# A transformer block with a mixture of experts: the order of eight groups' work in the middle stage

## The diff under test

Pipeline steps are finer: each group's chain now takes some 55 steps, every piece of an engine's work has a step of its own, groups are 17 steps apart, and the attention of groups 4 to 7 has its own offsets. The shared expert is taken out of the groups' chain and runs in twenty half pieces from step 126 on, which is one step before group 7's second feed-forward product; its results stay in SBUF, so `sh`, its stores and its loads are gone. The affine step behind the second normalisation and a residual addition move from POOL to DVE. The other residual (the first normalisation's output with gain and bias) is turned with the feed-forward input, biased by ACT and added by PE through a product with the identity in the accumulation, where DVE did it in three operations. The router's products use the bank `pKV` instead of two others. Four pairs of buffers get other places. In the first loop, five of the eight experts' weights are split into high and low halves at tiles 5 to 9 from the first load, and three at tiles 11, 13 and 15 from a second load, instead of eight from second loads spread over the loop.

```diff
-        STAGGER, FIRST, STAGES = 2, 5, 29
-        SHARED = 23
-        def pipeline(stage):
-            for step in range(STAGGER * (NG - 1) + STAGES - FIRST):
-                for n in range(NG):
-                    if 0 <= step - STAGGER * n + FIRST < STAGES:
-                        stage(n, n % GB, step - STAGGER * n + FIRST)
+        STAGGER = 17
+        LATE, PACE, STEPS = 6, 3, 184
+        SHARED = [126, 132, 138, 144, 150, 156, 162, 168, 174, 180]
+        def pipeline(attend, stage, shared):
+            for s in range(STEPS):
+                for n in range(NG):
+                    stage(n, s - STAGGER * n)
+                for n in range(GB, NG):
+                    attend(n, s - STAGGER * (n - GB) - LATE)
+                for m in range(NG + 2):
+                    for h in range(2):
+                        if s == SHARED[m] + h * PACE:
+                            shared(m, h)
...
 # POOL
-                if k == 10:
-                    affine(n, s_no[2], NY[n % 2], NY[n % 2], rows_s[:, 3, :], rows_s[:, 4, :], s_n2g, s_y2)
-                if k == 12:
-                    pool.wait_ge(s_no[3], n + 1)
-                    eng.tensor_tensor(row(X, n), row(X, n), NY[n % 2], ALU.add).then_inc(s_x1, 1)
-                if k == 20:
-                    pool.wait_ge(s_cpy, n + 1)
-                    hold(s_slot, n + 1, at=5 + g)
-                    scatter_rows(g, 0)
-                    scatter_rows(g, 1)
-                if k == 21:
-                    scatter_rows(g, 2)
-                    scatter_rows(g, 3)
+            def stage(n, k):
+                if k == 15:
+                    rstd(2, n)
+                    neg_mean(2, n)
+                if k == 27:
+                    rstd(3, n)
+                    neg_mean(3, n)
+                if k == 30:
+                    rstd(4, n)
+                if 45 <= k < 45 + 3 * T and (k - 45) % 3 == 0:
+                    send(n, (k - 45) // 3)
...
 # PE
+            def down(n):
+                pe.wait_ge(s_x1t, 2 * n + 2)
+                wait(pe, s_no[2], n)
+                for t in range(T):
+                    nc.tensor.matmul(pQKV[:, t * P:(t + 1) * P], X2T[:, t * P:(t + 1) * P], ident[:],
+                                     start=(t == 0), stop=False, skip_group_check=True)
+                pe.wait_ge(s_ge, (n + 1) * FC)
+                for t in range(T):
+                    for c in range(FC):
+                        m = nc.tensor.matmul(pQKV[:, t * P:(t + 1) * P], HT[:, c, t * P:(t + 1) * P], w2_s[:, c, :],
+                                             start=False, stop=(t == T - 1 and c == FC - 1), skip_group_check=True)
+                m.then_inc(s_dn, 1)
+            def shared_up(m, h):
+                pe.wait_ge(s_xfl, m + 1)
+                for c in (2 * h, 2 * h + 1):
+                    pe.wait_ge(*((s_ss1, m * EC + c - 1) if m * EC + c >= 2 else (s_r1, NG)))
+                    three(pF[c % 2][:], [v[:, 0, c * P:(c + 1) * P] for v in (E1H, E1L)],
+                          [XFHS[m], XFLS[m]]).then_inc(s_su, 1)
+            def shared_down(m, h):
+                if h == 0:
+                    pe.wait_ge(*((s_sh, m) if m else (s_r1, NG)))
+                    pe.wait_ge(s_w2, 16)
+                    pe.wait_ge(s_ss1, (m + 1) * EC)
+                for t in (2 * h, 2 * h + 1):
+                    for c in range(EC):
+                        s = nc.tensor.matmul(pPQ[:, t * P:(t + 1) * P], HS[m % 2][c][:, t * P:(t + 1) * P],
+                                             E2[:, 0, c, :], start=(c == 0), stop=(c == EC - 1))
+                if h:
+                    s.then_inc(s_sd, 1)
+            def shared(m, h):
+                if 1 <= m <= NG:
+                    shared_down(m - 1, h)
+                if 0 <= m < NG:
+                    shared_up(m, h)
+            def attend(n, k):     # k == 0: num_den, 1: turn_den, 5: turn_recip, 7: attn_out
+            def stage(n, k):      # k == 0: turn_n1, 2: up, 8: down, 31: turn_xf, 36: logits, 41: count_rows
...
 # ACT
+            def x1_turned(n):
+                wait(act, s_up, n * FC)
+                act.wait_ge(s_nT, n + 1)
+                A(X1T, pT[:], ACT.Identity, scale=cols_s[:, 0:1], bias=cols_s[:, 1:2]).then_inc(s_x1t, 1)
+                wait(act, s_dn, n)
+                A(X2T, pT[:], ACT.Identity, scale=cols_s[:, 0:1], bias=b12[:]).then_inc(s_x1t, 1)
+            def shared_out(m):
+                act.wait_ge(s_sd, m + 1)
+                A(SUM[m], pPQ[:], ACT.Copy).then_inc(s_sh, 1)
-                if k == SHARED + 5:
-                    act.wait_ge(s_sh, n + 1)
-                    act.dma_start(sh[n].rearrange("p (c f) -> p c f", c=CH), SH[n % 2]).then_inc(s_shst[n % 2], 16)
+            def stage(n, k):      # k == 0: x1_turned, 2: gelu, 17: norm2, 23: norm3, 32: copy_row, 33: xf_turned, 40: tanh_gap
...
 # DVE
-                if k == 6:
-                    dve.wait_ge(s_no[1], n + 1)
-                    x2, n1 = (u.rearrange("p (t d) -> p t d", t=T) for u in (XN[:, n], N1))
-                    v.tensor_tensor(x2, n1, rows_s[:, 0, :]..., ALU.mult).then_inc(s_n1g, 1)
-                    v.tensor_tensor(x2, x2, b12[:]..., ALU.add).then_inc(s_x2, 1)
-                if k == 9:
-                    v.tensor_tensor(R2, pQKV[:], XN[:, n], ALU.add).then_inc(s_r2, 1)
+            def affine_stats3(n):
+                dve.wait_ge(s_no[2], n + 1)
+                y = NY[n % 2].rearrange("p (t d) -> p t d", t=T)
+                v.tensor_tensor(y, y, rows_s[:, 0, :].unsqueeze(1).to_broadcast([P, T, D]), ALU.mult).then_inc(s_n2g, 1)
+                dve.wait_ge(s_n2g, n + 1)
+                v.tensor_tensor(y, y, rows_s[:, 1, :].unsqueeze(1).to_broadcast([P, T, D]), ALU.add).then_inc(s_y2, 1)
+                hold(s_y2, n + 1, at=3)
+                stats(3, n, NY[n % 2])
+            def add_stats4(n):
+                dve.wait_ge(s_no[3], n + 1)
+                v.tensor_tensor(row(X, n), row(X, n), NY[n % 2], ALU.add).then_inc(s_x1, 1)
+                hold(s_x1, n + 1, at=4)
+                stats(4, n, row(X, n))
+            def stage(n, k):      # k == 1: norm1, 13: stats2, 19: affine_stats3, 25: add_stats4, 28: norm4,
+                                  # 34: xf_lo, 38: choose, 41: place
```

More of the change, by code:

```diff
@@ L77, with build @@
 assert SPARE % (2 * P) == 0 and E // B <= FC and HID == GW
[L80 removed]
+def build(nc, xs, ys, x, wqkv, wqkT, omT, wo, cols, rows, w1, w2, ew1T, ew2T, gwT, out):
     x_v = x.rearrange("b (g p t) d -> (b g) p (t d)", p=P, t=T)
@@ L148, in build @@
         MID = sb("MID", [P, 5, GW])
-        N1, R2 = (MID[:, i, :] for i in range(1, 3))
+        N1, X2T = (MID[:, i, :] for i in range(1, 3))
         NY = [MID[:, 3, :], MID[:, 4, :]]
@@ L180, in build @@
         jb = sb("jb", [P, NBLK])
[L182 to L185, removed]
+        IND, INB = (HT[:, i, 0:NBLK * E].rearrange("p (j e) -> p j e", e=E) for i in range(2))
+        GTK = HT[:, 2, 0:E * NK].rearrange("p (e k) -> p e k", e=E)
+        CEM = HT[:, 3, 0:E * E].rearrange("p (a e) -> p a e", a=E)
         EJ = sb("EJ", [P, NBLK])
@@ L244, in build @@
         s_w, s_ew1, s_w2 = sem("weights_loaded"), sem("expert_w1_loaded"), sem("expert_w2_loaded")
-        s_stage = [sem(f"staged{i}") for i in range(E // B)]
+        s_stage = [sem(f"staged{i}") for i in range(STAGED)]
         s_const, s_prep_p, s_prep_v, s_prep_a = (
@@ L366, in _ @@
                              SPR[:, g * n // P:(g + 1) * n // P]).then_inc(s_spare, 16)
[L367 to L375, removed]
+            sp.wait_ge(s_batch, 1)
+            for m in range(STAGED):
+                w = ew1T[:, m + 1:m + 2, :].rearrange("p e h -> p (e h)")
+                sp.dma_start(W1S[:, m, :], w).then_inc(s_stage[m], 16)
             sp.wait_ge(s_fil, 4)
@@ L562, in _ @@
             zero_rows(SPR, 1, [[n, 2], [1, n // P]], RESULTS + E * BW, n // P)
-            for g in range(2, GB + 3):
-                rstd(0, g)
+            for n in range(2, GB + 3):
+                rstd(0, n)
             rstd(1, 0)
             rstd(0, NG - 1)
-            for g in range(1, GB):
-                rstd(1, g)
-            pipeline(stage)
+            for n in range(1, GB):
+                rstd(1, n)
+            def attend(n, k):
+                if k == 11:
+                    rstd(1, n)
+            def stage(n, k):
[7 more added lines that the diff above has]
+                    rstd(4, n)
+                if k == 31 and n == NG - 1:
+                    pool.wait_ge(s_num, 2 * NG)
+                    zero_rows(FIL, 3, [[BW, E], [1, 2]], RESULTS, 2)
+                if 45 <= k < 45 + 3 * T and (k - 45) % 3 == 0:
+                    send(n, (k - 45) // 3)
+            pipeline(attend, stage, lambda m, h: None)
             eng.memset(held[:, 2:3], 0.0).then_inc(s_take, 1)
@@ L714, in num_den @@
             def num_den(n):
+                if n % GB == 0:
+                    pe.wait_ge(s_dsc, n // GB + 1)
+                if n <= GB:
```

(221 more changed lines are left out.)

277 lines of the change are left out of this document (69 added, 208 removed).

## The program it belongs to

```python
x = x + layernorm(attn_block(layernorm(x)))     # x: 2 x 2048 x 128
x = x + layernorm(moe(layernorm(x)))

# attn_block: linear attention with random features, then a feed-forward
h = performer_attn(x, wq, wk, wv, wo, omega)    # 16 heads of 8, 32 features
x = layernorm(x + h) * ln1_g + ln1_b
h2 = gelu(x @ w1 + b1) @ w2 + b2                # 128 -> 512 -> 128
x = layernorm(x + h2) * ln2_g + ln2_b

# moe: 8 experts, the best 2 of each token, and a shared expert
shared = silu(x @ shared_w1.T) @ shared_w2.T    # 128 -> 512 -> 128
gates, idx = top_k(x @ gate_w.T, 2); gates = softmax(gates)
out = shared + sum_of_selected(gates * (silu(x @ w1_e.T) @ w2_e.T))
```

## Baseline

| | us |
|---|---|
| median of 3 runs | 607.22 (605.96 to 607.52) |
| profiled execution | 607.33 |
| its span | 605.6 |
| PE busy | 459.0 |
| PE weight load (PEld) busy | 354.4 |
| DVE busy | 296.1 |
| ACT busy | 260.7 |
| POOL busy | 273.2 |

### One profiled run, no edit

The page is one execution under the profiler, slowest core; times in us unless marked ns, Lnnn a source line. Parts: engine busy times, 40 slices in busy tenths (PEclk is TensorE's granted clock), DMA queues, the critical chain, the costliest instruction groups (busy, mean ns, idle before and its releaser), DMA issues.

```text
span 605.6 us, 10616 instructions
## 1 busy us (share of the span) xinstructions
PE 459.0 (76%) x3392; PEld 354.4 (59%) x3392; DVE 296.1 (49%) x1258; ACT 260.7 (43%) x540; POOL 273.2 (45%) x408
## 2 busy tenths in 40 slices
PE   4699999999979998689424755597999999996000
PEld 2477766667655666466213543376998888886000
DVE  6887785786571577995444402301222222221273
ACT  2654544444544466554542312333444444442043
POOL 7200000110001366678888875500656555566593
PEclk9999999999999999899758877787999999999555
DMA  8910000000000000001010221345222222221631
GB/s 293 324 69 18 17 21 1 2 1 1 2 0 1 1 2 1 1 2 36 18 37 27 64 71 53 117 122 168 64 73 77 82 72 74 73 62 44 233 124 69
DMA packets 23221, 38.09 MB, mean 63 GB/s; under 512 B 4384, under 2 KB 14880, under 8 KB 22912
## 3 DMA queue, kind: packets, MB, share of 16 engines
q1 hardware_dynamic: 13248, 23.78, 12.1%
q0 software_dynamic: 4544, 9.45, 4.7%
q10 hardware_dynamic: 5376, 4.20, 2.1%
HBM read 21.74 MB, written 15.66 MB: 62 GB/s over the span
## 4 chain that ended last, share of the span: by engine, by line
PE 55%; POOL 16%; DVE 9%; another core or an unknown queue 6%; issue 6%; ACT 5%; DMA 2%; POOLq 0%; DVEq 0%; ACTq 0%; SPq 0%
PE pPK L613 6%; PE pPQ L895 6%; POOL xs L505 5%; PE pPK L611 3%; PE pF L611 3%; PE pPK L612 3%; PE pKV L688 3%; PE pF L613 3%; PE pF L612 3%; PE pQKV L811 2%; PE pPK L804 2%; POOL rs L449 2%; PE pQKV L857 2%; PE pF L717 2%
## 5 line engine op out<-in xcount | busy, mean ns | idle before, releaser
L578 POOL DMA_INDIRECT ys<-MID,PQT x78 | 76.0, 974 | 24.3 <-issue 24.3
L445 POOL TENSOR_TENSOR ve<-mv,eps 128x4 f32<-128x4 f32 x40 | 8.1, 203 | 165.2 <-DVE mv L1117 165.0
L505 POOL DMA_INDIRECT xs<-PL,SLOT x64 | 63.0, 984 | 19.7 <-issue 19.7
L611 PE MATMUL pPK<-XFH,E1H 128*128 128x512 f16 x32 | 15.3, 478 | 51.5 <-ACT HT L1041 28.0
L1424 DVE TENSOR_SCALAR MID<-pPQ,PQT 128x128 f32<-128x128 f32 x38 | 11.6, 347 | 84.1 <-remote 75.8
L449 POOL TENSOR_TENSOR rs<-ve,halves 128x4 f32<-128x4 f32 x40 | 40.8, 1019 | 3.1
L438 POOL TENSOR_TENSOR held<-halves 128x1 f32<-128x1 f32 x47 | 9.2, 196 | 71.7 <-DVE MID L1424 63.7
L895 PE MATMUL pQKV<-E,HT 128*128 x320 | 39.0, 275 | 0.0
L611 PEld LDWEIGHTS pPK<-XFH,E1H 128*128 128x128 f16 x32 | 3.8, 118 | 59.4 <-ACT HT L1041 31.5
L895 PEld LDWEIGHTS pQKV<-E,HT 128*128 128x128 f32 x320 | 37.3, 192 | 0.2
L895 PE MATMUL pPQ<-E,HT 128*128 x304 | 37.0, 275 | 0.0
(11 more groups left out here) (258 smaller groups left out, 1303.1 us busy)
## 6 DMA issues: line engine op xcount, KB each, us to landing
PQT<-xs SPq DMA_DIRECT2D x39, 132.0 KB
PQT<-in_ew1T SPq DMA_DIRECT2D x1, 2304.0 KB, 10.0
E<-in_ew2T SPq DMA_DIRECT2D x1, 2304.0 KB, 11.2
X<-in_x SPq DMA_DIRECT2D x8, 256.0 KB, 6.5
HT<-in_ew1T SPq DMA_DIRECT2D x8, 256.0 KB, 4.7
sh<-PK ACTq DMA_DIRECT2D x8, 256.0 KB
PQT<-sh SPq DMA_DIRECT2D x8, 256.0 KB, 4.3
PQT<-ys SPq DMA_DIRECT2D x4, 512.0 KB
```

Source lines behind the costliest of these rows:

```text
L505: eng.indirect_dma_start(xs, bass.IndirectOffsetOnAxis(SLOT[:, g, t, a:a + 1], 0), PL[:, g, t, a, :], None).then_inc(s_scat[g], 16)
L578: eng.indirect_dma_start(ys, bass.IndirectOffsetOnAxis(XS[q][:, t, ID_AT:ID_AT + 1].bitcast(U32), 0), Y[q][:, t, :], None).then_inc(s_ysc[ ...
L611: nc.tensor.matmul(o, a[0], b_[0], start=True, stop=False)
```

## A guess before measuring

POOL's 15.5 us per group plus in-order stalls gave a 17 to 18 us pace: 176 + 7 x 17.5 = 299, feed-forward 12, shared expert 52 to about 363, routing near 365, filling 7: 372, 42 us earlier, so 566 us (550 to 590).

## On the chip

Change in run time: +0.68%.

The changed kernel takes 609.68 us (median of 28 runs, 604.09 to 613.47), the kernel before 605.81 us (28 runs beside it). The ratio is 1.0068, with a 95% interval of 1.0048 to 1.0087: it is slower by 0.7%, where 7% less was forecast. The profiled execution took 609.89 us.

A forecast was written before the change was run, and what follows sets the result against it.

The forecast's parts named there:

- The pace of the groups: Feed-forward and routing of eight groups: one group every 17 to 18 us, with stalls of in-order queues included.
- GpSimd's 15.5 us: POOL's work per group: eight scatters with their issue, 10.3 us, and three roots with small operations, about 5 us.
- the sum: Time to the first expert block: from group 0's normalisation at 176 us through groups and shared expert to 372 us.
- group 7's own feed-forward: Last group's feed-forward: starts at 299 us and ends some 12 us later.
- filling the block loop: Before the first expert block: 7 us from group 7's routing and scatters ending near 365 us, to 372 us.
- TensorE's busy time per group: PE's work per group in feed-forward and routing, without the shared expert: (155.7 - 52)/8 = 13 us.
- The size of the shared expert's run: Shared expert in one run after group 7's feed-forward: 6.5 us per group, 8 x 6.5 = 52 us, to about 363.
- The shared stores' waits: In the old chain the shared expert waits for its own stores; the change takes these stores out of the chain.
- the scatters start earlier: Routing: with groups one behind another, the first scatter no longer waits until all groups are under way; no size given.
- the block loop and the end: From the first expert block to the kernel's end: claimed to stay as they are.
- The strongest way to the other side: Groups' chain: every wait stalls an in-order engine, pace 25 us, about 616 us; chance of a slower kernel 0.05.

## Review

### Why the prediction was wrong

The forecast was 566 us and the kernel took 609.7. The direction was wrong too: 0.7% slower instead of 7% faster.

**The main cause.** The new order makes each group's period as long as a ring of waits over all engines' lists, with TensorE at a lower clock: 21.3 us on average where 17.5 were forecast. It then puts the shared expert behind the last group. Without the shared expert (one run of each order) the new order starts the first expert block at 388.1 us and the old one at 396.8, a gain of only 8.7 us. Even there its last scatter is issued at 381.5 us, against 382.5 in the old order, though its first comes 37 us earlier: the groups themselves came through hardly sooner, and most of the 8.7 us is that the row-filler writes end earlier (381.8 against 391.8 us). The shared expert adds 30.7 us to the new order and only 17.7 us to the old one. The sum is the measured delay of the first block, 4.3 us (418.8 against 414.5 us).

**The pace of the groups: the step that failed.** The prediction took the busiest engine's work per group (GpSimd's 15.5 us), added some stalls and came to 17.5 us. The trace shows an average of (330.1 - 181.2)/7 = 21.3 us from one group's turned input to the next, 23.4 us with attention beside it and 20 us without, while no engine was full. This alone is 7 x 3.8 = 27 of the 47 us by which the first block is later than forecast. Of the rest, about 5 us stand before group 0's input is turned (the sum began at 176 us), 2 in group 7's own feed-forward (14.4 instead of 12 us) and 21 in the shared expert's run. The other way go 8 us: the first block follows that run's end by 1.3 us, where the sum had 9, 7 of them for filling the block loop, from no row. GpSimd's work was sized well enough (12.7 of 20 us busy, a scatter at 1.0 us with 0.3 us of issue), but it didn't set the pace. What sets it is the sum of the pieces around the ring. With VectorE's normalisation of the feed-forward input moved half a period ahead, and no work changed, the kernel was about 8 us faster; that this was not 20 us shows that the next link of the ring was close behind.

**The clock, which the prediction left out.** TensorE waited about 3 us before it turned each group's input, and the granted clock in the groups' stretches was 0.76 to 0.86. The up product took 5.5 to 6.7 us there, and 4.0 us at the full clock. With three unused products put into these waits, the clock was 1.00, the period of groups 4 to 7 fell from 20 to 17.5 us, and the time fell by 14 us, to 0.984 of the kernel before. On this the Trainium skill (TensorE: Matmul & The Clock Gate, What's actually happening) says that the array gets either its full 2.4 GHz or half of it, by how busy it was before. The trace agrees as far as it shows: behind a wait of 3.1 us, from 203 to 208 us, while group 1's up product ran, the granted clock was 0.55, and with TensorE at work it was 1.00 from 208 to 224 us. TensorE's busy time per group, forecast at 13 us, came to 123/8 = 15.4 us between 181 and 344.5 us. That is still less than a period; what the sum left out is that these products stand in the ring, one behind another, at the clock that follows a wait.

**The size of the shared expert's run.** The prediction took 8 x 6.5 = 52 us; it took about 72 us, from 345 to 417.5. Part of it is the order of the halves: a group's down product waits for two silus and a copy behind the up half just ahead of it, and a group takes 8.3 us. With up put before down it took 6.4 us and the kernel was about 10 us faster. 8.1 us are a single wait of ScalarE whose cause is open (below). And its place: with three groups' up products and two groups' down products put between the feed-forwards of groups 4 to 7, group 7 was no later than before (327.95 against 330.1 us) and the kernel was about 10 us faster. There that work cost nothing on balance, as the clock rose to 0.98 with it; in one run behind the last feed-forward it stands in the chain that sets the end.

**What was right.** The shared stores' waits are gone, the scatters start earlier (236.5 instead of 270.5 us), and the block loop and the end are about unchanged (189.2 against 191.1 us). The strongest way to the other side named in the prediction, in-order waits that stretch the pace to 25 us, was the right mechanism with too small a chance (by the prediction's own sum that pace gives 566 + 7 x 7.5 = 618 us, not 616): the pace was 21.3 us, and the longer run of the shared expert did the rest.

**What stays open.** The experiments' gains (8, 14, 10 and 10 us) were measured one by one, and no run combines them; they may overlap, so their sum does not explain the 44 us of the miss. What of the ring is left at full clock (21 us in groups 1 to 3) was not taken apart.

### What to carry to other kernels

A software pipeline with a fixed order per engine has a period of its own: follow the chain of waits through one period until it comes back to the same instruction, and sum its links; the busiest engine is only a lower bound. Time the chain's matmuls at the clock that they will be granted behind their waits, not at that of a dense stretch. Work that nobody waits for, such as the shared expert here, belongs in the waits of such a ring, where it kept the clock up here and cost no time on balance, and not in one run at the end.

### What the runs showed of the hardware that was not expected

In the changed kernel ScalarE waits 8.1 us, until 401.4 us, with "remote" as the releaser, inside the shared expert's run:

```profile
390.30 11.55 SPq L388 DMA_DIRECT2D xs<-PQT  x8
...
401.36 1.27 ACT L1044 ACTIVATE PQT<-pF,wunscale 128x512 f32<-128x512 f32 x2 [8.10 <-remote]
```

The products that it reads had ended by 395.6 us. The first row shows the eight row-filler writes to DRAM beside it. With idle products on TensorE the same wait lasted 8.13 us, until 385.9 us, and the writes ran from 374.8 for 11.6 us; with the feed-forward's input made earlier it lasted 8.16 us, until 394.8, beside writes from 383.6 for 11.5 us; with up before down it lasted 8.2 us, until 392.4 us, before a copy instead of a silu, beside writes from 381.3 for 12.6 us. With three groups' share in the waits it was 6.6 us, until 392.0, and there it began about 1 us ahead of the writes. So it comes beside these writes in five kernels, but group 7's scatters run in the same stretch in each of them (in the changed kernel from 389.9 to 399.8 us). What ScalarE waited for is not in the traces, and no run here takes the writes or the scatters away.
